# Key-query weights of a pair in one transfer instead of two, and value weights likewise, in a vision tower kernel

**Profiler page.** One profiled execution on the slowest core, in us unless ns is written; L12 is line 12 of the kernel. 1 busy time (PEld: TensorE's weight loads), 2 busy tenths in 40 slices (PEclk: granted clock), 3 DMA queues, 4 the chain that ended last, 5 costly groups with the idle time before them and its releaser, 6 DMA issues.

```text
span 462.2 us, 11303 instructions; the slowest of 8 cores (458.0 to 462.2 us)
## 1 busy us (share of the span) xinstructions
PE 391.0 (85%) x4556; PEld 291.9 (63%) x4556; DVE 135.4 (29%) x391; ACT 122.7 (27%) x445; POOL 29.0 (6%) x84
## 2 busy tenths in 40 slices
PE   0999989889976898998668889996889899979875
PEld 0999876565644566776445667764556577656674
DVE  4000110123220348520001477300014592101494
ACT  1021021116220256121002473211113732111561
POOL 0000000001000001100010020000100200100030
PEclk9999999989997999999879999999789999999858
DMA  7999999999999999999999999999999999992000
GB/s 198 346 296 359 327 341 324 346 330 344 330 334 336 336 329 341 337 334 335 331 339 337 338 324 336 338 332 335 341 328 341 344 329 337 332 330 82 1 1 9
DMA packets 23229, 138.72 MB, mean 300 GB/s; under 512 B 2805, under 2 KB 3530, under 8 KB 14602
## 3 DMA queue, kind: packets, MB, share of 16 engines
q1 hardware_dynamic: 22224, 137.09, 88.8%
q10 hardware_dynamic: 954, 0.89, 0.7%
HBM read 137.58 MB, written 0.40 MB: 299 GB/s over the span
## 4 chain that ended last, share of the span: by engine, by line
PE 42%; DMA 42%; DVE 6%; ACT 3%; issue 3%; POOL 2%; SPq 1%; ACTq 0%; POOLq 0%
DMA ring<-in_wkq 40%; PE ps_w L449 15%; PE ps_kq L449 11%; PE ps_o L449 8%; PE ps_v L449 3%; DMA ring<-in_w3t 2%; PE ps_mix L449 2%; DVE work L1112 2%; PE ps_att L449 2%; ACT d_stack L887 1%; PE ps_att L579 1%; SPq L434 1%; DVE work L1104 1%; DVE work L1122 1%; POOL d_part L1207 1%
## 5 line engine op out<-in xcount | busy, mean ns | idle before, releaser
L449 PE MATMUL ps_kq<-ring,xring 128*8 128x96 f32 (+1 forms) x2328 | 126.0, 294 | 36.4 <-DMA ring<-in_wkq 36.1
L449 PEld LDWEIGHTS ps_kq<-ring,xring 128*8 128x8 f32 (+1 forms) x2328 | 93.5, 112 | 56.2 <-issue 48.7
L449 PE MATMUL ps_v<-ring,xring 128*64 128x192 f32 x744 | 81.6, 341 | 1.1 <-DMA ring<-in_wv 1.1
L1017 DVE TENSOR_TENSOR kT_sb<-ps_att,p 96x256 f32<-96x256 f32 x32 | 13.5, 421 | 171.3 <-PE ps_att L579 171.3
L449 PEld LDWEIGHTS ps_v<-ring,xring 128*64 128x64 f32 x744 | 45.5, 137 | 22.7 <-issue 16.0
L449 PE MATMUL ps_o<-wout,work 128*128 128x192 f32 (+1 forms) x240 | 43.0, 345 | 0.9 <-DVE work L1122 0.5
L896 ACT ACTIVATE work<-ps_w,neglam 128x128 f32<-128x128 f32 (+1 forms) x120 | 32.4, 349 | 23.7 <-DVE work L1104 23.4
L449 PEld LDWEIGHTS ps_o<-wout,work 128*128 128x128 f32 (+1 forms) x240 | 33.9, 178 | 3.6 <-DVE work L1122 1.9
L1112 DVE TENSOR_TENSOR_SCAN work<-work 128x544 f32<-128x544 f32 (+5 forms) x35 | 33.4, 955 | 1.1 <-ACT work L896 1.0
L825 ACT ACTIVATE probT<-ps_att 128x16 f32<-128x16 f32 x32 | 5.9, 183 | 100.2 <-PE ps_att L449 100.1
L814 ACT ACTIVATE prob<-ps_att,smax 40x64 f32<-40x64 f32 x32 | 9.9, 309 | 80.7 <-DVE smax L1028 80.5
(11 more groups left out here) (160 smaller groups left out, 349.1 us busy)
## 6 DMA issues: line engine op xcount, KB each, us to landing
ring<-in_wkq SPq DMA_DIRECT2D x64, 1152.0 KB, 28.1
ring<-in_wv SPq DMA_DIRECT2D x63, 576.0 KB, 27.2
xring<-in_x SPq DMA_DIRECT2D x16, 768.0 KB, 28.8
ring<-in_w3t SPq DMA_DIRECT2D x3, 768.0 KB, 12.0
work<-in_w2t SPq DMA_DIRECT2D x1, 2304.0 KB, 20.3
wout<-in_w1t SPq DMA_DIRECT2D x1, 2304.0 KB, 27.2
wout<-in_wout SPq DMA_DIRECT2D x1, 2304.0 KB, 24.9
ring<-in_w SPq DMA_DIRECT2D x1, 576.0 KB, 6.4
```

The source lines that it names most:

```text
L449: return nc.tensor.matmul(o, l, r, start=start, stop=stop, skip_group_check=True)
L1017: v.tensor_tensor(kT_sb[:, :, :, :].rearrange("p h e c -> p (h e) c"), ps_att[0:DH, 0:256].rearrange("p (i c) -> p i c", c=NB), bk[:, n, : ...
```

**Old kernel.**

| | us |
|---|---|
| time, median of 3 (lowest to highest) | 466.43 (466.05 to 466.62) |
| span of the profiled execution, slowest core (7) | 462.2 |
| spans of the other cores | 458.0 to 461.8 |
| TensorE matmul busy in that span | 391.0 (85%) |
| VectorE / ScalarE / GpSimd busy | 135.4 / 122.7 / 29.0 |
| share of the chain that ended last: DMA of the key-query weights | 40% |

**Computes.**

```python
flat = x.reshape(b_, 3, ND, P, ND, P).transpose(0, 2, 4, 1, 3, 5).reshape(b_, N, INF)   # 64 x 64 x 768
q = jnp.einsum('bnf,nfd->bnd', flat, Wq) + bq        # Wq, Wk, Wv: 64 x 768 x 192, float32
k = jnp.einsum('bnf,nfd->bnd', flat, Wk) + bk
v = jnp.einsum('bnf,nfd->bnd', flat, Wv) + bv
scores = jnp.einsum('bnd,cnd->nbc', q, k) / jnp.sqrt(jnp.float32(ATT))
attn = jnp.einsum('nbc,cnd->bnd', jax.nn.softmax(scores, axis=-1), v)
...
ln = (attn - mu) / jnp.sqrt(var + EPS) * ln_g + ln_b
att = ln + flat @ p1_w + p1_b
...                                                  # five linear layers, softmax
h = concatenate([cls_tok, h]); h = h + ssm(layernorm(h)); h = h + ffn_int8(layernorm(h))
```

**Patch.** For all pairs but the last, one transfer brings both key-query halves, and one brings both value halves; source and destination are written as partition, half, column. TensorE waits once per pair for each, before chunk 0. The last pair keeps its two key-query and three value transfers, with semaphores of their own for the later parts. Bytes, order of the queue and the waits for free slots are the same.

```diff
-        kq_loaded, v_loaded = ([[sem(f"{name}{s}{i}") for i in range(2)] for s in range(RING)] for name in ("kq_loaded", "v_loaded"))
+        kq_loaded, v_loaded = ([sem(f"{name}{s}") for s in range(RING)] for name in ("kq_loaded", "v_loaded"))
+        late_keys_loaded, late_values_loaded = sem("late_keys_loaded"), sem("late_values_loaded")
...
                 at = (n % RING * 3 + 2) * PIECE
-                for i in range(2):
-                    chunks = 2 if n == NPAIR - 1 and i == 1 else KT // 2
-                    sp.dma_start(ring[:, at + i * PIECE // 2:at + i * PIECE // 2 + chunks * 2 * D],
-                                 a["wv"][n, i][:, 0:chunks * 2 * D]).then_inc(v_loaded[n % RING][i], 16)
-                if n == NPAIR - 1:
+                if n < NPAIR - 1:
+                    sp.dma_start(ring[:, at:at + PIECE].rearrange("p (i c) -> p i c", i=2),
+                                 a["wv"][n].rearrange("i p c -> p i c")).then_inc(v_loaded[n % RING], 16)
+                else:
+                    sp.dma_start(ring[:, at:at + PIECE // 2], a["wv"][n, 0]).then_inc(v_loaded[n % RING], 16)
+                    sp.dma_start(ring[:, at + PIECE // 2:at + PIECE - 2 * D],
+                                 a["wv"][n, 1][:, 0:2 * 2 * D]).then_inc(late_values_loaded, 16)
                     sp.dma_start(ring[:, at + PIECE - 2 * D:at + PIECE],
                                  a["wv"][n, 1][:, 2 * 2 * D:]).then_inc(last_values_loaded, 16)
...
-                    for i in range(2):
-                        at = ((n % RING) * 3 + i) * PIECE
-                        sp.dma_start(ring[:, at:at + PIECE], a["wkq"][n, i]).then_inc(kq_loaded[n % RING][i], 16)
+                    at = n % RING * 3 * PIECE
+                    if n < NPAIR - 1:
+                        sp.dma_start(ring[:, at:at + 2 * PIECE].rearrange("p (i c) -> p i c", i=2),
+                                     a["wkq"][n].rearrange("i p c -> p i c")).then_inc(kq_loaded[n % RING], 16)
+                    else:
+                        sp.dma_start(ring[:, at:at + PIECE], a["wkq"][n, 0]).then_inc(kq_loaded[n % RING], 16)
+                        sp.dma_start(ring[:, at + PIECE:at + 2 * PIECE], a["wkq"][n, 1]).then_inc(late_keys_loaded, 16)
...
                 if part < 2:
-                    pe.wait_ge(kq_loaded[n % RING][part], 16 * (n // RING + 1))
+                    if part == 0:
+                        pe.wait_ge(kq_loaded[n % RING], 16 * (n // RING + 1))
+                    elif n == NPAIR - 1:
+                        pe.wait_ge(late_keys_loaded, 16)
...
-                    if k % (KT // 2) == 0:
-                        pe.wait_ge(v_loaded[n % RING][k // (KT // 2)], 16 * (n // RING + 1))
+                    if k == 0:
+                        pe.wait_ge(v_loaded[n % RING], 16 * (n // RING + 1))
+                    if n == NPAIR - 1 and k == KT // 2:
+                        pe.wait_ge(late_values_loaded, 16)
```

**Predicted.** The prediction took the kernel to be bound by its input where the change acts. Removing transfers gave 0 us and added waiting made the sum 0 to +1.5 us, likeliest +0.3: 466.7 us, range 463.3 to 469.0.

**Effect.** The kernel now needs 0.71% more time.

The kernel became slower: 468.83 us (median of 6 executions, 468.21 to 471.62) against 465.92 us for the kernel before on the same chip. The ratio is 1.0071, 95% interval 1.0042 to 1.0101. All six executions count in the ratio, and the highest, 471.62 us, carries some of it: the means without it give 1.0064, the medians 1.0062. The profiled execution has a span of 466.9 us on core 7 against 462.2 us before; the other cores went from 458.0 to 461.8 us to 463.7 to 466.7 us.

What follows compares the result with a forecast made beforehand.

Steps and rivals of the forecast that it cites:

- two terms of up to 1 us: At pair 30: its whole value transfer may come up to 1 us late, and TensorE may start the last pair up to 1 us late.
- the kernel is bound by its input: Where the change acts: DMA share 1.00, about 336 GB/s coming in, TensorE working 87 us of 100.
- a tail of 48 us: Behind the last key-query weights, issued at 391.07 and landing 23.55 us later: about 48 us that hang on that landing.
- taking out 62 transfers gains nothing: In the stream of loads: 62 fewer transfers but no byte fewer, no price per transfer seen, so 0 us.
- The strongest way to the other side: At the DMA engines: some 0.05 us per transfer beside its bytes, 3 us less, 463.4 us; faster by over 0.2% got 0.31.
- TensorE catches up, because it is idle for 13 us in 100: At each pair's start: waiting for the second half, 3.5 us, is mostly absorbed by 13 us idle per 100.
- TensorE may start the last pair up to 1 us late: At the end, around pair 30, where TensorE waited 3.3 us in all: last pair starts up to 1 us late.
- the whole value transfer of pair 30 costs up to 1 us: Pair 30's values, issued at 394.8 and used from 420.28: a whole transfer may come up to 1 us late.

**Why the prediction was wrong in size, though it named the wait.**

**The main cause.** The kernel took 468.83 us against 465.92, and on another chip 468.79 us against 465.56 (ratios 1.0071 and 1.0077, each with one high execution; 1.0064 and 1.0055 without it). It lost this mainly because TensorE begins pair 30, the last but one, only when all its keys and queries are there: it waits in one piece and then runs at half the clock for a while. With that one wait moved and everything else as before, the kernel took 467.40 us against 465.56, ratio 1.0042 (1.0025 to 1.0059), over half of the loss. With the wait for whole keys in all pairs but 30 and 31, whole values up to pair 30, and split transfers, it took 465.97 us, ratio 1.0008 (0.9994 to 1.0021). Both kinds of wait together gave 1.0049 (1.0029 to 1.0068), about what the two give added.

The prediction had two terms of up to 1 us, gave their sum as 0 to 1.5 us and thought 0.3 us likeliest, which is no change that can be measured. It gave a faster kernel a chance of 0.31 and a slower one 0.32, so it did not forecast the direction; it only put the right wait among its terms.

**That the kernel is bound by its input.** Right until the last pairs. The DMA engines stay at a share of 1.00 after the change, with 332 to 335 GB/s from 100 to 400 us. But in the kernel after no transfer stands on the chain from the beginning of pair 30 on, at 408.71 us; from there TensorE's own work sets the time. The prediction hung a tail of 48 us on the landing of the last key-query weights. The landing it read, at 414.6 us in the kernel before, was that of the first half of pair 31; the second half was not waited for.

**That taking out 62 transfers gains nothing.** Right that it gains nothing. The rate was 336 GB/s before and 333 after on core 7 from 100 to 200 us, and no kernel with merged transfers was faster than its counterpart. By the Trainium skill (DMA: Bandwidth & Descriptors, Bandwidth) larger transfers are faster, 341 GB/s at 1 MB and 425 at 16 MB for a core alone. With all eight cores loading, this case's traces don't show such a rise: the rate was 336 GB/s with transfers of 1152 KB and 333 GB/s with 2304 KB. What holds it was not tested.

**The strongest way to the other side, 0.05 us of DMA time for each transfer, 3 us in all.** It didn't happen. No run shows such a price.

**That TensorE catches up, because it is idle for 13 us in 100.** Right for pairs 0 to 29, as the ratio of 1.0008 with the whole waits kept there shows. Wrong at the end, and here the prediction failed: an average over the kernel was used for a place behind which there are only two pairs. Before the change TensorE had, on the core that set the time, 3.3 us of idle time in all from 396 us to the end of the loading. That was its whole reserve, for a start that comes one half of the keys later, 3.5 us.

**That TensorE may start the last pair up to 1 us late.** This is the term of the sum that was mis-sized, and no row was behind its 1 us. On the core that set the time, pair 30 began at 408.71 instead of 402.72 us, 6.0 us late. Of that the second half came 3.9 us behind the first before the change (406.62 against 402.72 us), and the rest is that everything landed 2.1 us later in that execution. The last pair began at 421.02 instead of 414.76 us, 6.3 us late where the prediction had at most 1. The spans differ by 4.7 us, because the first 36 matmuls of the last pair took 1.76 us at the full clock, where before the change they took 3.24 us behind a wait of 2.10 us. Why everything landed 2.1 us later in that execution stays open: in a second trace the kernel with merged transfers brought its bytes no later than kernels with split ones on the same chip.

**What the prediction left out: the clock.** Three waits of 0.67, 0.55 and 2.10 us became one of 5.13 us, and behind it the granted clock was 0.53 and then 0.62 for 8 us, mostly 1.2 instead of 2.4 GHz. The first 12 matmuls took 2.19 instead of 1.20 us and the next 12 took 4.21 instead of 2.22 us: 3.0 us more for the same work. It ate what TensorE could have caught up. The prediction had no term for it. What it costs can be read in the kernel with only the wait of pair 30 moved: from the beginning of pair 30 to the end two cores at the full clock took 55.1 us, six at the lower clock 56.9 to 57.9 us, with no transfer waited for. Had all kept the full clock and found their values there, its slowest core would have ended at 463.3 instead of 465.2 us, an estimate from these spans. In the kernel after, core 7 took 58.2 us for the same stretch (466.9 less 408.71), so up to 3.1 of its 4.7 us may be the clock. An attempt to buy the clock back did not show this gain: with 9 products that nothing reads in the wait, the matmuls took 1.20 us on all cores, but the kernel still took 466.83 us, ratio 1.0058 (1.0036 to 1.0080). On its slowest core TensorE reached pair 30 late, at 407.32 us, and there the 3.19 us of products were additional work. So the wait as the cause is shown; how its cost divides between the late start and the clock is an estimate.

**That the whole value transfer of pair 30 costs up to 1 us.** It was no step of the loss in the changed kernel, where TensorE came to these values later than they did: the core with the span of 466.9 us waited for no transfer from 396 us on but for the keys of pair 30. With values alone merged the ratio was 1.0017 (1.0005 to 1.0030), about 0.8 us, which agrees with the size that was given.

**What stays open.** The waits may not explain all of it. The changed kernel stands at 1.0071 and 1.0077, or 1.0064 and 1.0055 without one high execution each, and all its waits with split transfers at 1.0049: 0.1 to 0.3% more, which the intervals don't separate. Likewise the changed kernel with the keys of pair 30 split again stands at 1.0036 (1.0021 to 1.0051), and the same waits with split transfers at 1.0008 (0.9994 to 1.0021). These two intervals just touch, and the kernels ran on different chips. If it is the merged transfers themselves, the traces don't decide it: on one chip the bytes left after 400 us were 19.4 us' worth with merged and 19.5 and 19.6 us' worth with split transfers, on the other 18.5 and 18.6 us' worth with merged keys and 17.9 and 17.4 with split ones. It was not followed further.

**What to carry to other kernels.**

Where a stream of loads feeds an engine with some slack, coarser waits can be free in the middle (here 1.0008) and be paid at the end (1.0042 for one of them): look at the idle time that remains behind the last few loads, not at the average. If transfers are merged, keep those split behind which the consumer has no reserve left; here the last pair alone was one too few, and with the keys of the last but one split too, a loss of 0.36% of the 0.71% was still there. Where the DMA share is already 1.00 and larger transfers in the same trace move no more bytes per second, merging has nothing to win.

**What the runs showed of the hardware.**

Idle time gathered into one piece can cost more than its own length. Before the change, three waits of 3.3 us in all left core 7 at full clock for pair 30 (12 matmuls in 1.20 us), with the clock at about half for some 3 us only after the longest of them. One wait of 5.13 us was followed by about 7 us at mostly half the clock, and it came to 3.0 us of additional matmul time in 24 matmuls. All eight cores showed it in that execution, and seven in the second one.

The length of the wait alone does not settle it. In the kernel with one wait moved a core kept the full clock behind a wait of 3.18 us; in the changed kernel cores lost it behind 2.20 and 2.42 us. What else decides was not tested.

Merging transfers two by two, for 62 fewer, changed nothing in the share of the DMA engines (1.00 before and after) and gave no measurable time back.
